# Soft-MoE feed-forward with slot-row down projections and a reordered front, and L2 score matmuls cut differently

## What was changed

Each pair of experts now has its down projection with the hidden activations as the stationary side: 64 slots of one expert, of one lane, give 64 output rows, and the two experts of a pair fill rows 0 to 63 and 64 to 127 of one PSUM tile. So the outputs arrive with slots in the rows; the final transposes and ScalarE's copies of them are gone, and the bias comes from a row tile loaded by two broadcast DMAs. The combine of lanes 0 and 1 is interleaved with the last down projection and accumulates in banks that are free by then. In the front, token-first transposes and slot matmuls of different lanes are interleaved, VectorE copies lanes 0 and 1 (token-first) and 0 and 2 (slot-first) where ScalarE copied all, and the hidden tiles are four instead of two. In L2 the mask covers the 128 token columns alone, and the products of queries and keys are made for the context and the token columns apart.

```diff
--- before.py
+++ after.py
@@ -484,21 +484,27 @@
     LANES = 4
     TURNS = B // LANES
     s = semaphores(nc, ctx, "f0", "w vecs se se_stats se_mv se_ve se_r se_n se_ps gs bs set stats mv var_eps rstd x1 "
-                   "stats2 mv2 var_eps2 rstd2 x2 xg xs xst_ps xst lt_ps lt_max lt_neg lt_exp lt_r dt d_ps d "
-                   "sl_ps sl l_ps l_max l_neg c ct_ps ct gu_ps gelu h eo_ps eot eoe_ps eo y_ps yr yg free")
+                   "stats2 mv2 var_eps2 rstd2 x2 xg xs xst_ps xst lt_ps lt_max lt_neg lt_exp lt_r dt d_ps d_v d "
+                   "sl_ps sl l_ps l_max l_neg c ct_ps ct_v ct gu_ps gelu h eo_ps eot y_ps yr yg free")
 
     def nth(turn, lane):
         return turn * LANES + lane + 1
 
+    def nth_2(turn, i):
+        return turn * 2 + i + 1
+
     def nth_e(turn, e):
         return turn * E + e + 1
+
+    def nth_p(turn, p):
+        return turn * NC + p + 1
 
     with ExitStack() as mem:
         def sb(name, shape, dt=F32):
             return mem.enter_context(nc.sbuf_tensor("f0_" + name, shape, dt))
 
         wg, wu, wd = sb("wg", [D, E, F]), sb("wu", [D, E, F]), sb("wd", [128, E, 2, D])
-        bg, bu, bd = sb("bg", [128, E, 2]), sb("bu", [128, E, 2]), sb("bd", [D, E])
+        bg, bu, bd = sb("bg", [128, E, 2]), sb("bu", [128, E, 2]), sb("bd", [128, NC, D])
         g_row, b_row = sb("g_row", [128, D]), sb("b_row", [128, D])
         slot_g, slot_b, scale = sb("slot_g", [D, 1]), sb("slot_b", [D, 1]), sb("scale", [D, 1])
         gs, bs = sb("gs", [D, 1]), sb("bs", [D, 1])
@@ -509,7 +515,7 @@
         t_all = sb("t_all", [128, LANES, NC, S])
         sl_all = sb("sl_all", [D, LANES, NS])
         hg = [sb(f"hg{k}", [128, 2, LANES * SE]) for k in range(2)]
-        hh = [sb(f"hh{k}", [128, 2, LANES * SE]) for k in range(2)]
+        hh = [sb(f"hh{k}", [128, 2, LANES * SE]) for k in range(4)]
         se = d_all[:, 0, :].rearrange("p (c d) -> p c d", d=D)
         lane = [Names(
             stats=sb(f"stats{l}", [S, 6]), mv=sb(f"mv{l}", [S, 2]), var_eps=sb(f"var{l}", [S, 1]),
@@ -523,7 +529,8 @@
         ps = [mem.enter_context(nc.psum_tensor(f"f0_ps{l}", [128, 2, 512], F32)) for l in range(LANES)]
         gate_ps = [ps[2 * k][:, 0, :].rearrange("p (c n) -> p c n", c=2) for k in range(2)]
         up_ps = [ps[2 * k][:, 1, :].rearrange("p (c n) -> p c n", c=2) for k in range(2)]
-        eo_ps = [ps[2 * k + 1][:, 0, 0:LANES * SE] for k in range(2)]
+        eo_ps = [ps[2 * k + 1][:, 0, :].rearrange("p (b n) -> p b n", n=D) for k in range(2)]
+        y_ps = [ps[b][:, 1, 0:D] for b in (1, 3, 0, 2)]
         block = mem.enter_context(nc.Block())
 
         def flat(p):
@@ -537,8 +544,11 @@
                              (slot_g[:], io.slot_g.unsqueeze(1)), (slot_b[:], io.slot_b.unsqueeze(1)),
                              (scale[:], io.scale.partition_broadcast(128))):
                 sp.dma_start(dst, src).then_inc(s.vecs, 16)
-            for dst, src in ((wg[:], io.Wg), (wu[:], io.Wu), (wd[:], io.Wd), (bg[:], io.bg), (bu[:], io.bu), (bd[:], io.bd)):
+            for dst, src in ((wg[:], io.Wg), (wu[:], io.Wu), (wd[:], io.Wd), (bg[:], io.bg), (bu[:], io.bu)):
                 sp.dma_start(dst, src).then_inc(s.w, 16)
+            for half in range(2):
+                sp.dma_start(bd[64 * half:64 * half + 64], io.bd.rearrange("(p two) d -> two p d", two=2)[half]
+                             .partition_broadcast(64)).then_inc(s.w, 16)
 
         @block.tensor
         def _(pe):
@@ -547,29 +557,39 @@
                 mm = pe.transpose(ps[0][:, c // 4, c % 4 * 128:c % 4 * 128 + 128], se[:, c, :], m.ident[:])
             mm.then_inc(s.se_ps, 1)
             pe.wait_ge(s.set, 1)
-            pe.wait_ge(s.w, 96)
+            pe.wait_ge(s.w, 112)
             with pe.Fori(0, TURNS) as t:
                 for l in range(LANES):
                     pe.wait_ge(s.xs, nth(t, l))
-                    pe.wait_ge(s.free, nth(t, l))
                     pe.transpose(ps[l][:, 0, 0:S], lane[l].xs[:], m.ident[:]).then_inc(s.xst_ps, 1)
                 for l in range(LANES):
                     pe.wait_ge(s.xst, nth(t, l))
+                    pe.wait_ge(s.free, nth(t, (2, 0, 3, 1)[l]))
                     for c in range(NC):
                         mm = pe.matmul(ps[l][:, c // 4, c % 4 * S:c % 4 * S + S], set_[:, c, :], lane[l].xst[:],
                                        start=True, stop=True)
                     mm.then_inc(s.lt_ps, 1)
-                for l in range(LANES):
+                def token_first(l):
                     pe.wait_ge(s.dt, nth(t, l))
                     for c in range(NC):
                         mm = pe.transpose(ps[l][:, c // 4, c % 4 * 128:c % 4 * 128 + 128], lane[l].t[:, c, :], m.ident[:])
                     mm.then_inc(s.d_ps, 1)
-                for l in range(LANES):
-                    pe.wait_ge(s.d, nth(t, l))
+
+                def slots(l):
+                    pe.wait_ge(s.d_v if l < 2 else s.d, nth_2(t, l % 2))
                     for n in range(2):
                         mm = pe.matmul(ps[l][:, n, :], lane[l].xs[:], lane[l].d[:, 512 * n:512 * n + 512],
                                        start=True, stop=True)
                     mm.then_inc(s.sl_ps, 1)
+
+                token_first(0)
+                slots(0)
+                token_first(1)
+                token_first(2)
+                slots(1)
+                token_first(3)
+                slots(2)
+                slots(3)
                 for l in range(LANES):
                     pe.wait_ge(s.sl, nth(t, l))
                     for n in range(2):
@@ -585,7 +605,7 @@
                 def gate_up(e):
                     k = e % 2
                     if e < 2:
-                        pe.wait_ge(s.ct, nth(t, 2 * k + 1))
+                        pe.wait_ge(s.ct_v, nth_2(t, k))
                     else:
                         pe.wait_ge(s.h, nth_e(t, e - 2))
                     rhs = sl_all[:, :, SE * e:SE * e + SE]
@@ -594,32 +614,43 @@
                             mm = pe.matmul(out[:, c, :], w[:, e, 128 * c:128 * c + 128], rhs, start=True, stop=True)
                     mm.then_inc(s.gu_ps, 1)
 
-                def down(e):
-                    k = e % 2
-                    pe.wait_ge(s.h, nth_e(t, e))
-                    if e >= 2:
-                        pe.wait_ge(s.eot, nth_e(t, e - 2))
-                    for c in range(2):
-                        mm = pe.matmul(eo_ps[k], wd[:, e, c, :], hh[k][:, c, :], start=(c == 0), stop=(c == 1))
+                def down(p):
+                    k = p % 2
+                    pe.wait_ge(s.h, nth_e(t, 2 * p + 1))
+                    if p < 2:
+                        pe.wait_ge(s.ct, nth_2(t, p))
+                    else:
+                        pe.wait_ge(s.eot, nth_p(t, p - 2))
+                    for l in range(LANES):
+                        for c in range(2):
+                            for half in range(2):
+                                e = 2 * p + half
+                                mm = pe.matmul(eo_ps[k][64 * half:64 * half + 64, l, :],
+                                               hh[e % 4][:, c, SE * l:SE * l + SE], wd[:, e, c, :],
+                                               start=(c == 0), stop=(c == 1))
                     mm.then_inc(s.eo_ps, 1)
 
+                def combine(l, first, last):
+                    for p in range(first, last):
+                        pe.wait_ge(s.eot, nth_p(t, p))
+                        mm = pe.matmul(y_ps[l], lane[l].t[:, p, :], lane[l].d[:, 128 * p:128 * p + 128],
+                                       start=(p == 0), stop=(p == NC - 1))
+                    if last == NC:
+                        mm.then_inc(s.y_ps, 1)
+
                 gate_up(0)
-                for e in range(E):
-                    if e + 1 < E:
-                        gate_up(e + 1)
-                    down(e)
-                pe.wait_ge(s.eot, nth_e(t, E - 1))
-                for l in range(LANES):
-                    for c in range(NC):
-                        mm = pe.transpose(ps[l][:, c // 4, c % 4 * 128:c % 4 * 128 + 128],
-                                          lane[l].sl[:, 128 * c:128 * c + 128], m.ident[:])
-                    mm.then_inc(s.eoe_ps, 1)
-                for l in range(LANES):
-                    pe.wait_ge(s.eo, nth(t, l))
-                    for c in range(NC):
-                        mm = pe.matmul(ps[l][:, 0, 0:D], lane[l].t[:, c, :], lane[l].d[:, 128 * c:128 * c + 128],
-                                       start=(c == 0), stop=(c == NC - 1))
-                    mm.then_inc(s.y_ps, 1)
+                gate_up(1)
+                for p in range(NC - 1):
+                    gate_up(2 * p + 2)
+                    gate_up(2 * p + 3)
+                    down(p)
+                combine(0, 0, NC - 2)
+                down(NC - 1)
+                combine(1, 0, NC - 1)
+                combine(0, NC - 2, NC)
+                combine(1, NC - 1, NC)
```

(95 more changed lines are left out.)

## The program it belongs to

```python
def _L0_ffn_ref(x, ...):
    x = _layernorm(x, norm_g, norm_b)
    se = _layernorm(slot_embeds, slot_g, slot_b) * scale
    logits = jnp.einsum('bnd,esd->bnes', x, se)
    dispatch = jax.nn.softmax(logits, axis=1)
    combine = jax.nn.softmax(logits.reshape(x.shape[0], x.shape[1], -1), axis=-1)
    slots = jnp.einsum('bnd,bnes->besd', x, dispatch)
    gate = jax.nn.gelu(jnp.einsum('besd,edf->besf', slots, Wg) + bg[None, :, None, :], approximate=False)
    up = jnp.einsum('besd,edf->besf', slots, Wu) + bu[None, :, None, :]
    eout = jnp.einsum('besf,efo->beso', gate * up, Wd) + bd[None, :, None, :]
    eout = eout.reshape(eout.shape[0], -1, eout.shape[-1])
    return jnp.einsum('bns,bso->bno', combine, eout)

def _L2_xattn_ref(x, mem, Wq, Wkv, Wout, bout):
    ...
    dots = jnp.einsum('bhid,bhjd->bhij', q, k) * scale
    mask = j_idx > i_idx + mem_len
    dots = jnp.where(mask[None, None], -jnp.inf, dots)
    attn = jax.nn.softmax(dots, axis=-1)
    ...
```

## Where the time went without the edit

| what | value |
|---|---|
| time, median of 3 | 2863.31 us |
| profiled execution | 2855.18 us, span 2853.5 us |
| mean granted TensorE clock | 0.924 |
| PE busy | 2407.6 us (84%) |
| DVE busy | 1594.0 us (56%) |
| ACT busy | 1271.1 us (45%) |
| L603 PE, down projections, busy | 133.1 us |
| L1318 PE, L2 scores, busy | 125.6 us |

### Profiler output for the unedited kernel

How to read it: one execution, slowest core, us unless ns; L and a number is a source line. 1 busy time by engine, 2 the same in 40 slices (tenths; PEclk the granted TensorE clock), 3 DMA queues, 4 the chain that set the end, 5 groups by cost and what they waited for, 6 DMA issues and landing times. The chain is left out here.

```text
span 2853.5 us, 48446 instructions
## 1 busy us (share of the span) xinstructions
PE 2407.6 (84%) x18499; PEld 1675.2 (59%) x18574; DVE 1594.0 (56%) x4423; ACT 1271.1 (45%) x2498; POOL 609.0 (21%) x756
## 2 busy tenths in 40 slices
PE   5999999599989989997899998999999456888361
PEld 2777777477777777876566664455555223655341
DVE  4999999554454544545666664444444573454401
ACT  3667666255544554454433231333333473444130
POOL 2444444100000000003200003222221234120414
PEclk9999999799999999999999999999999556999586
DMA  2000000200000000001000000000000002000122
GB/s 82 4 2 3 3 3 1 99 1 0 0 0 0 0 0 0 0 0 45 1 1 0 0 1 11 2 2 1 2 2 2 1 0 67 2 2 2 45 62 70
DMA packets 33210, 36.94 MB, mean 13 GB/s; under 512 B 5136, under 2 KB 27056, under 8 KB 32432
## 3 DMA queue, kind: packets, MB, share of 16 engines
q1 hardware_dynamic: 25344, 22.08, 2.4%
q10 hardware_dynamic: 5680, 8.75, 1.0%
q0 software_dynamic: 2048, 4.20, 0.5%
HBM read 26.62 MB, written 8.39 MB: 12 GB/s over the span
## 5 line engine op out<-in xcount | busy, mean ns | idle before, releaser
L146 POOL TENSOR_TENSOR f_rstd<-f_var,minus_half 128x1 f32<-128x1 f32 (+1 forms) x136 | 79.8, 604 | 985.4 <-DVE f_var L128 805.9
L1598 DVE TENSOR_REDUCE a_low<-a_s 128x4 f32<-128x820 f32 x128 | 129.4, 1011 | 230.4 <-PE a_s L1318 230.4
L768 DVE SCALAR_TENSOR_TENSOR f_hh<-f_ps,f_bu,f_hg 128x256 f32<-128x256 f32 x256 | 111.3, 479 | 166.6 <-ACT f_hg L652 166.6
L652 ACT ACTIVATE f_hg<-f_ps,f_bg 128x256 f32<-128x256 f32 x256 | 106.7, 470 | 207.0 <-PE f_ps L594 206.9
L1067 ACT ACTIVATE f_silu<-f_up 128x512 f32<-128x512 f32 x128 | 76.4, 597 | 227.4 <-PE f_up L1015 227.4
L1143 DVE TENSOR_TENSOR f_hid<-f_silu,f_up 128x512 f32<-128x512 f32 x128 | 87.9, 687 | 108.2 <-ACT f_silu L1067 106.2
L603 PE MATMUL f_ps<-f_hh,f_wd 128*128 128x256 f32 x512 | 133.1, 382 | 16.3 <-DVE f_hh L768 16.3
L1024 PEld LDWEIGHTS f_y<-f1w_w,f_hid 128*128 128x128 f32 x1024 | 123.1, 192 | 26.8 <-issue 26.8
L594 PE MATMUL f_ps<-f_sl_all,f_wg 128*128 128x256 f32 x512 | 133.1, 382 | 5.8 <-ACT f_t_all L648 5.8
L1014 PE MATMUL f_up<-f_xt,f1w_w 128*128 128x512 f32 x256 | 133.4, 603 | 2.9 <-DVE f_hid L1143 2.8
L1015 PE MATMUL f_up<-f_xt,f1w_w 128*128 128x512 f32 x256 | 131.5, 595 | 0.0
(11 more groups left out here) (450 smaller groups left out, 5965.6 us busy)
## 6 DMA issues: line engine op xcount, KB each, us to landing
f1w_w<-in_L_ffn_W ACTq DMA_DIRECT2D x3, 1024.0 KB, 7.1
f_wg<-in_L_ffn_Wg SPq DMA_DIRECT2D x1, 2048.0 KB, 9.2
f_wu<-in_L_ffn_Wu SPq DMA_DIRECT2D x1, 2048.0 KB, 13.6
f3w_w<-in_L_ffn_w ACTq DMA_DIRECT2D x1, 2048.0 KB, 8.0
f_rows_in<-f_zeros SPq DMA_DIRECT2D x4, 512.0 KB, 4.0
f_rows<-f_rows_in SPq DMA_DIRECT2D x8, 256.0 KB, 4.5
f_rows_out<-f_rows SPq DMA_DIRECT2D x8, 256.0 KB, 2.3
out_x<-x_res SPq DMA_DIRECT2D x1, 2048.0 KB, 8.7
```

The source lines that it names most:

```text
L146: pool.tensor_tensor(out, in_, m.minus_half[0:in_.shape[0], 0:n], ALU.pow).then_inc(done, 1)
L652: ge = act.activation(hg[e % 2][:, c, :], gate_ps[e % 2][:, c, :], ACT.Gelu, bias=bg[:, e, c:c + 1])
L768: mul = dve.scalar_tensor_tensor(hh[k][:, c, :], up_ps[k][:, c, :], bu[:, e, c:c + 1], hg[k][:, c, :], ALU.add, ALU.mult)
L1598: dve.tensor_reduce(low_g, s_ps[:, :, 0:2 * SK].rearrange("p g (j n) -> p g j n", j=PAIR), AX.X, ALU.max, negate=True).then_inc(s.mx, 1)
```

## On the chip

The edit saved 2.2% of the run time.

The kernel with the change takes 2799.44 us (median of 4 runs, 2797.35 to 2800.66) against 2861.69 us before (4 runs). The ratio is 0.978, 95% interval 0.9763 to 0.9797: 62 us faster.

A forecast was written before the change was run, and what follows sets the result against it. The prediction took TensorE to bound both changed parts, with some waits for ScalarE and VectorE. Eight L0 turns of 9.1 us (73 us) plus 12 us in L2 gave 2863 - 85 = 2778 us, 8 in 10 within 2750 to 2822.

The forecast's parts named there:

- 9.1 us a turn: L0 feed-forward: 5.0 us from a turn's end plus 4.1 us from its front; eight turns give 73 us.
- The front: L0 turn's front: two lanes' slot matmuls beneath the exponentials save 3.4 us, sharing the last copies 0.7 us: 4.1 us.
- The end of a turn: L0 turn's end: 32 transposes (3.4 us) and waits of 0.97 and 0.58 us go: 5.0 us.
- The wait of 0.97 us: L0 turn's end: wait ahead of the last down projection, claimed to be filled by combine matmuls.
- "No change" for the narrow down projections: L0 expert pairs: 32 narrow records at 55 ns take 1.76 us, like two old down projections of 0.9 us.
- The strongest way to slower: L0 down projections: halves don't overlap, 1.8 us more a pair, 115 us in all, about 2893 us; slower 0.09.
- L2, forecast as 12 us: L2 scores: mask cut from 410 to 256 columns saves 16 us over 128 units, counted as 12 us.
- the 4 us that the forecast set aside for more weight loads: L2 scores: split keys need more weight loads, so 12 us was counted in place of 16 us.
- Its 0.17 us for one mask of 410 columns: L2 scores: each unit has two masks of about 0.17 us; shrinking them to 256 columns saves 0.13 us a unit.

## Looking back

### Why the prediction was right in direction and high in size

The forecast was 2778 us (2750 to 2822), 85 us faster; the kernel became 62 us faster, 2799 us. The main cause of the gain: in each of eight turns of the L0 feed-forward, TensorE lost a stage of 32 transposes and the waits around it at the end, and started its slot matmuls earlier in the front. A turn, from its first logits to the next turn's, fell from 92.32 to 85.12 us. With the old front put back the new kernel took 2832 us (33 us more, by the ratios to the kernel before), with the old down projections, the old end of a turn and the old bias load 2825 us (27 us more), with L2's old scores 2813 us (12 us more). These carry some 7 us of uncertainty, the second one 10 us, and taken back one at a time they add up to 72 us, not 62. Read by the turn they do add up: 89.45 us with the old front and 87.99 us with the old end (in its turns at the full clock) are 4.3 and 2.9 us more than 85.12 us, together the 7.2 us of a turn. The forecast had 9.1 us a turn.

**The front, forecast as a gain of 4.1 us a turn, gave 4.3 us, though not all where it was expected.** The forecast had the slot matmuls of two of the four lanes done beneath the exponentials of the softmax over tokens. Only the first lane's are: they start at 747.89 in the trace of the new kernel, the last exponential ends at 751.67 and the second lane's start at 752.06. So the next stage, the logits of the second softmax, begins 21.28 us after the first logits in place of 24.06 us, 2.8 us sooner where 3.4 us were forecast (from a start before the change near 769.9, where the trace has 770.16). From there to the first gate matmul it gained 0.9 us, with 0.7 us forecast: 3.7 us in all, from 35.65 to 31.99 us. Another 0.6 us came behind the first gate matmul: ScalarE makes two copies there where it made four, its first gelu starts 2.52 us after the first gate matmul in place of 3.08 us, and TensorE waits less for the first product.

**The end of a turn, forecast as 5.0 us, was mis-sized low.** From the first gate matmul to the next turn's logits took 56.67 us before and 53.14 us after, 3.5 us less, and 0.6 us of this belong to the new front, so 2.9 us. The expert loop within grew by 8 x 0.38 = 3.0 us, so the end itself gave 5.9 us. The forecast had counted the transposes (3.4 us) and two waits (0.97 and 0.58 us). Of the rest, 0.38 us is a wait of the next turn's x transposes for the last lane's residual, which is gone too; the other 0.5 us was not separated. The wait of 0.97 us was not filled by combine matmuls, as forecast: the narrow group of the pair before covers the last product.

**"No change" for the narrow down projections was the step that failed.** The price of the matmuls was right: 32 records in 1.73 us, 54 ns each, with 55 ns forecast. What the forecast left out is the change of form. Before, the weight loads of gate, up and down projections ran without a gap; now 0.33 us without a weight load stand ahead of each narrow group and 0.17 us behind it, and a pair of experts takes 5.55 us in place of 5.17 us. 64 pairs x 0.38 us are 24 us, about the size of the whole shortfall, as the other misses nearly cancel. Cutting each narrow group into two, with the same matmuls, put the same gaps around each half and cost 26 us more: 20 us in 56 pairs that became 0.35 us longer, the rest in more turns with a lower granted clock in their front. The Trainium skill, in "TensorEngine Tiling (Array Packing)", section "Key Properties", states that changing the tiling mode, not merely the tile, drains the TensorE; the trace agrees, with these 0.33 and 0.17 us. The trace of the kernel before could have told it: in L2, the weight load of the wide matmul that follows the 32-row score products comes after a gap of 0.59 us.

```profile
1909.17 0.30 PEld L1386 LDWEIGHTS a_tail<-wout,a_ot 128*128 128x128 f32 x2 [0.59 <-issue]
```

**The strongest way to slower, that the two halves of the array don't overlap, did not come.** It was brought about by running all matmuls of one half before those of the other: that cost 1.36 us a pair and 87 us in all, 2886 us against 2859 us for the kernel before beside it, one run of each. So the whole gain hangs on the order of the innermost loop.

**L2, forecast as 12 us, is worth 12 us, but only 4.9 us of it show between the two traces.** Timeline of before, the products of a score unit and the instruction behind them:

```profile
1908.29 0.96 PE L1318 MATMUL a_s<-a_km,a_qt 32*128 32x410 f32 x4
1909.17 0.49 PE L1386 MATMUL a_tail<-wout,a_ot 128*128 128x128 f32 x2
```

and of after, with the mask ahead of them:

```profile
1861.26 0.40 PE L1377 MATMUL a_s<-causal,identb 128*128 128x256 bf16 x2
1861.59 0.96 PE L1382 MATMUL a_s<-a_km,a_qt 32*128 32x154 f32 x8
1862.48 0.49 PE L1450 MATMUL a_tail<-wout,a_ot 128*128 128x128 f32 x2
```

The products begin 0.33 us after their mask, where they began 0.45 us after it (1907.84) before, and cutting them in two cost nothing: they hold TensorE for 0.88 us before and 0.89 us after. So the 4 us that the forecast set aside for more weight loads were not needed. Its 0.17 us for one mask of 410 columns stands in no row (two of them and the gap behind them take 0.45 us), but the 0.13 us that it took off a unit is near the 0.12 us measured here. Over 16 units only 0.09 us a unit came, so the sum was right in part by luck; where the rest went is not shown. The residual of every fourth sequence, before:

```profile
1827.64 0.34 DVE L1623 SCALAR_TENSOR_TENSOR x_res<-a_tail,tg,x_res 128x128 f32<-128x128 f32 x1
...
1883.68 0.34 DVE L1623 SCALAR_TENSOR_TENSOR x_res<-a_tail,tg,x_res 128x128 f32<-128x128 f32 x1
```

and after:

```profile
1783.28 0.34 DVE L1687 SCALAR_TENSOR_TENSOR x_res<-a_tail,tg,x_res 128x128 f32<-128x128 f32 x1
...
1837.84 0.34 DVE L1687 SCALAR_TENSOR_TENSOR x_res<-a_tail,tg,x_res 128x128 f32<-128x128 f32 x1
```

56.04 and 54.56 us for four sequences, at a granted clock of 1.00, make 11.8 us over 32. About seven of them were lost at the entry of the stage. In its first three stretches of 15 us the granted clock was 0.60, 0.83 and 1.00 before, and 0.64, 0.61 and 0.72 after. TensorE has two levels there, 1.2 and 2.4 GHz, so these means are 17 us at the lower one before and 31 us after, and 14 us more at half speed are about 7 us, as an estimate. In the 20 us ahead of the stage TensorE was busy for 15.2 us before and 15.6 us after. With L2's old scores in the new kernel the clock was 0.64, 0.61 and 0.73, and the score products took 447.4 us from first to last, 12.7 us more than with the new ones at the same clock. With L2's new scores but each narrow group of the feed-forward cut into two it was 0.62, 0.70 and 1.00, and they took 430.6 us. So the loss does not come with L2's change. Whether it comes with what runs earlier in the kernel or differs between executions stays open, as each kernel has one trace.

**The start of the feed-forward was not in the forecast.** Its first logits came 4.2 us later. 2.5 us of that were there before the stage began, in code that the change does not touch; in the seven traces (before, after and the five variants) that point lies anywhere from 535.5 to 539.9 us. The other 1.7 us stand behind the bias load, which is now two loads of 256 KB, landing last of the weights. From the stage's first load to the first logits the two kernels with the old bias load take 24.6 and 24.0 us, the five with the new one 25.6 to 26.7 us.

**The account.** Between the profiled runs: 54.4 us less in the feed-forward, 4.9 us less in L2, 4.2 us more at the start, 0.6 us less elsewhere, 55.7 us in all. From the forecast's 85 us to this: 24 us less for the changes of form, 7 us and 2 us more for the end and the front, 7 us less for the clock at L2's entry, 4 us less at the start, and 3 us less because the first and the last turn and one with a lower clock gained 6.1, 6.5 and 5.8 us instead of 7.2 us. The medians differ by 62 us; the profiled run of the kernel before, 2855 us, was faster than the four timed beside it (2860 to 2866 us).

### What to carry to other kernels

Turning a matmul around so that its output has the rows the next matmul wants can remove a whole stage of transposes and copies, and matmuls of half the columns of the array cost no more than full-width ones for the same work if neighbours alternate between the halves (32 records in 1.73 us, as before). But each change between wide and narrow forms cost about 0.2 us of TensorE here (0.38 us for going there and back), so group the narrow ones: count the switches, not the matmuls. And price a form from the distance between starts, together with the idle time of the weight loads around it; the busy time of overlapping records fell here (133.1 to 125.9 us) while the loop grew.

### What the runs showed of the hardware that was not expected

- The weight load of a new form starts late: 0.33 us of idle behind float32 matmuls of 256 columns, 0.17 us behind those of 128 columns and 0.59 us behind the 410 columns of L2's old scores, where equal forms of 256 columns follow each other with none in the expert loop.
- Narrow matmuls on one half alone go at 97 ns a record, and alternating halves at 54 ns: nearly, but not fully, twice the rate.
- The same L2 instructions took 439.6 us in one kernel and 447.4 us in another, with a granted clock of 0.60, 0.83 and 1.00 against 0.64, 0.61 and 0.73 in their first three stretches of 15 us and 1.00 against 0.96 in the last 40 us. A stage's gain of 1% should not be judged from its span in one trace.
- In the front of a turn the granted clock fell to 0.50 for some 3 us in all eight turns of the kernel before, in one turn of the kernel after and in six with the narrow groups cut in two. In the new front such a turn was 1.4 to 1.7 us longer. In the old front it falls (757 to 761 us in the kernel before) while the slot matmuls still wait for ScalarE, whose exponentials end at 760.5 us. What decides whether it comes was not found.
